# The opening of a fused attention and feed-forward kernel in another order, with side jobs moved between beats

### What does this kernel compute?

```python
def attn(x, w_qkv, w_ky, w_proj):              # x: (8, 512, 256), 16 heads of 16
    q, k, v = heads(x @ w_qkv.T); k_y = heads(x @ w_ky.T)
    L   = q @ k.T * 0.25;  L_y = q @ k_y.T * 0.25
    agg = sum(exp(clip(L_y, -15, 15)) * causal, -1) + 1e-6
    r   = log(abs(L) + 1e-6) - log(agg + 1e-6)
    w   = softplus(r) * causal
    A   = w / (sum(w, -1) + 1e-6)
    return merge(A @ v) @ w_proj.T
def ffn(x):                                    # 256 -> 1024 -> 1024 -> 1024 -> 256
    h = silu(x @ w1.T * s1) * (x @ w2.T * s2)
    h = gelu(h @ h1.T * c1);  h = gelu(h @ h2.T * c2)
    return h @ w3.T * s3
x = layernorm(x + attn(x));  x = layernorm(x + ffn(x))
```

### Which lines change?

Before the first slot: the x split runs as soon as x has landed, the first ky projection precedes the first q projection, and the latter goes to the accumulator bank; each kind of weight is put in order by an engine of its own (q on ACT, ky on DVE, k on POOL) and split by itself; the q weights are loaded and `q_stack` of unit 0 is written by ACT's DMA queue, the rest by SP's; the low halves of the first q and ky are made on DVE, not on POOL; four matmuls of zeros go to PE ahead of all. In the slots: at beats 0 and 3 the clip is made in two instructions, each followed by the `absolute` of its half; the x split moves from beat 0 of the second slot of a batch to beat 5 of the first; the division is cut in two parts, the second at beat 0 of the next slot; `turn` moves from beats 0 and 2 to 2 and 3; the norm's statistics are taken half by half at beats 5 and 3; the q projection is made in two pieces around `scores_w`; the second matmul of the value sums comes behind `scores_w`; the weight checks move from beats 0 to 3 to beats 0, 2, 3, 4; and the high part of `qc` is stacked without waiting for the low part.

```diff
...
+WARM = 4
+CHECK_BEATS = (0, 2, 3, 4)
+EARLY = (0, CHUNKS)
+CLIPS = (2, 3, 4, 6, 7, 8)
...
+        def clipped(k, t):
+            return CLIPS[-1] * k.index + CLIPS[t]
+        def check_step(t, check):
+            if not check or t not in CHECK_BEATS:
+                return None
+            s = CHECK_BEATS.index(t)
+            return s if (check != "first" or s > 0) and (check != "last" or s == 0) else None
         def y_pair(t, i):
...
+        def natural_order(n, kt, half):
+            m = slice(P * half, P * half + P)
+            return (w_in[:, kt, n, m].rearrange("p (q r d) -> p q r d", q=PAIRS, r=2),
+                    w_raw[:, kt, n, m].rearrange("p (r d q) -> p q r d", r=2, d=HD))
...
-            slot(Unit(0, 1), w=(3, 4, 5), before=(True, False), x=1)
+            slot(Unit(0, 1), w=(3, 4, 5), before=(True, False))
...
-            slot(Unit(1, 1), x=2, divide=0, check="first")
+            slot(Unit(1, 1), divide=0, check="first")
...
-                slot(Unit(j, 1), x=j + 1, divide=j - 1, norm=j - 2, check="mid")
+                slot(Unit(j, 1), divide=j - 1, norm=j - 2, check="mid")
...
         @block.sync
...
-            for n in range(3):
+            for n in (1, 2):
...
             def stack_qc(v, g):
+                reach_alone(sp, w_scores, BEATS * (v.index - 1) + CHUNKS * (g + 1), sp_passed)
+                reach_alone(sp, qc_hi_made, v.index + 1, sp_passed)
+                stack(qc_stack[g][:], 0, qc_hi, g, qc_stacked[g])
...
-                reach_alone(sp, w_scores, BEATS * (v.index - 1) + CHUNKS * (g + 1), sp_passed)
-                stack(qc_stack[g][:], 0, qc_hi, g, qc_stacked[g])
...
             def load_piece(k, s, check):
...
-                if check and check != "last":
-                    load_piece(k, 2, check)
...
-                    load_piece(k, 3, check)
+                    load_piece(k, 2, check)
...
+                if check and check != "last":
+                    load_piece(k, 3, check)
...
-            stack_q(Unit(0, 0), 0)
-            stack_ky(Unit(0, 0), 0)
+            sp.wait_ge(ky_hi_made, 1)
+            for order in range(2):
+                stack(ky_stack[0][:, order, :], order, ky_hi, 0, ky_stacked[0])
+            sp.wait_ge(ky_lo_made, 1)
+            for order in range(2):
+                stack(ky_stack[0][:, order, :], 1 - order, ky_lo, 0, ky_stacked[0])
...
-            q_rest(Unit(0, 0))
-            ky_rest(Unit(0, 0))
+            pool.wait_ge(kind_in[2], 16)
+            for kt in range(DT):
+                for half in range(2):
+                    nc.gpsimd.tensor_copy(*natural_order(2, kt, half)).then_inc(kind_made[2], 1)
...
         @block.scalar
         def _(act):
+            act.dma_start(w_raw[:, :, 0, :], a["w4"][:, :, 0, :]).then_inc(kind_in[0], 16)
...
-            def natural_order(n):
-                act.wait_ge(kind_in[n], 16)
-                for kt in range(DT):
...
-            def split_weights():
-                act.wait_ge(kind_made, 3 * 2 * DT)
-                nc.scalar.copy(w_hi[:], w_in[:, :, 0:2, :]).then_inc(w_hi_made, 1)
+            def split_weights(n):
+                act.wait_ge(kind_made[n], 2 * DT)
+                nc.scalar.copy(w_hi[:, :, n, :], w_in[:, :, n, :]).then_inc(w_hi_made, 1)
...
-                    if t == 0 and 3 in w and k.half == 1:
+                    if t == 0 and 3 in w:
...
-                    if t == 0 and x is not None:
-                        split_x(x)
+                    if t == 5 and next_x is not None:
+                        split_x(next_x)
...
-                    if t == 0 and output is not None:
-                        turn_keep(output, 0)
...
-                    if t == 2 and output is not None:
-                        turn_keep(output, 1)
+                    if t in (2, 3) and output is not None:
+                        turn_keep(output, t - 2)
...
-                    if t < STEPS and check and (check != "first" or t > 0) and (check != "last" or t == 0):
-                        piece_halve(k, t)
+                    if check_step(t, check) is not None:
+                        piece_halve(k, check_step(t, check))
...
-            natural_order(0)
-            natural_order(2)
...
-            split_weights()
-            q_keep(Unit(0, 0))
+            act.wait_ge(kind_in[0], 16)
+            for kt in range(DT):
+                for half in range(2):
+                    nc.scalar.copy(*natural_order(0, kt, half)).then_inc(kind_made[0], 1)
+            split_weights(1)
+            split_weights(0)
+            ky_keep(Unit(0, 0))
+            q_keep(Unit(0, 0), acc)
...
-            ky_keep(Unit(0, 0))
+            for place, half, made in ((0, q_hi, q_hi_made), (1, q_lo, q_lo_made)):
+                act.wait_ge(made, 1)
+                there, here = q_stack[0][place:P:2, :], half[0:64, :]
+                act.dma_start(there.bitcast(F32), here.bitcast(F32)).then_inc(q_stacked[0], 16)
...
+            nc.vector.memset(acc_copy[:], 0.0).then_inc(warm_made, 1)
...
-            def split_weights():
-                dve.wait_ge(w_hi_made, 1)
-                nc.vector.tensor_tensor(w_lo[:], w_in[:, :, 0:2, :], w_hi[:].bitcast(F32), ALU.subtract).then_inc(w_lo_made, 1)
+            def split_weights(n, place):
+                dve.wait_ge(w_hi_made, place)
+                nc.vector.tensor_tensor(w_lo[:, :, n, :], w_in[:, :, n, :], w_hi[:, :, n, :].bitcast(F32), ALU.subtract).then_inc(w_lo_made, 1)
...
+            def clip_half(k, t, i):
+                cols = CHUNK_COLS[t % CHUNKS]
+                reach(dve, exp_done, 2 * y_beat(k, t) + i + 1)
+                tiles = e_ring[:, t % E_RING, 2 * i:2 * i + 2, 0:cols]
+                nc.vector.tensor_scalar(tiles, tiles, math.exp(CLIP), math.exp(-CLIP), ALU.min, ALU.max).then_inc(e_clipped, 1)
+            def absolute(k, t, pairs=(0, 1)):
...
-                for i in range(2):
+                for i in pairs:
...
             def normalise(b):
+                add_base(b)
+                divide_sums(b)
+            def add_base(b):
...
-                reach(dve, att_step, start + 3)
+            def divide_sums(b):
+                sums = base_v[:].rearrange("p i h d -> p (i h) d")
+                reach(dve, att_step, ATT_STEPS * b + 3)
...
-                    if y:
-                        clip(k, t)
-                    if t in w:
-                        absolute(k, t)
-                    if t == 0 and x is not None:
-                        split_x(x)
+                    if y and t in w and t in EARLY:
+                        for i in range(2):
+                            clip_half(k, t, i)
+                            absolute(k, t, (i,))
+                    else:
+                        if y and t in EARLY:
+                            for i in range(2):
+                                clip_half(k, t, i)
+                        elif y:
+                            clip(k, t)
+                        if t in w:
+                            absolute(k, t)
+                    if t == 0 and output is not None:
+                        divide_sums(output)
...
-                        norm_statistics(nc, dve, norm, norm_tiles)
+                        norm_rows(nc, norm, 1, norm_tiles)
+                        norm_aggregate(nc, dve, norm, norm_tiles)
...
+                    if t == 5 and next_x is not None:
+                        split_x(next_x)
+                    if t == 5 and output is not None:
+                        reach(dve, res_made, 2 * output + 1)
+                        norm_rows(nc, output, 0, norm_tiles)
                     if t == 5 and divide is not None and not final:
-                        normalise(divide)
-                    if t < STEPS and check and (check != "first" or t > 0) and (check != "last" or t == 0):
-                        compare_piece(k, t)
-            natural_order(1)
+                        add_base(divide)
+                    if check_step(t, check) is not None:
+                        compare_piece(k, check_step(t, check))
+            dve.wait_ge(kind_in[1], 16)
+            for kt in range(DT):
+                for half in range(2):
+                    nc.vector.tensor_copy(*natural_order(1, kt, half)).then_inc(kind_made[1], 1)
...
-            split_weights()
+            split_weights(1, 1)
+            split_weights(0, 2)
+            dve.wait_ge(ky_hi_made, 1)
+            nc.vector.tensor_tensor(ky_lo[:], ky_full[:], ky_hi[:].bitcast(F32), ALU.subtract).then_inc(ky_lo_made, 1)
+            dve.wait_ge(q_hi_made, 1)
+            nc.vector.tensor_tensor(q_lo[:], q_full[0][:], q_hi[:].bitcast(F32), ALU.subtract).then_inc(q_lo_made, 1)
...
-                for kt in range(DT):
+                for kt in kts:
...
-                    nc.tensor.matmul(misc[:], hi, xq_hi[:, kt, :], start=kt == 0, stop=False)
-                    nc.tensor.matmul(misc[:], lo, xq_hi[:, kt, :], start=False, stop=False)
```

(99 more changed lines are left out.)

### What does the profiler show before the change?

One profiled execution on the slowest core, in us unless ns is written; L12 is line 12 of the kernel. 1 busy time (PEld: TensorE's weight loads), 2 busy tenths in 40 slices (PEclk: granted clock), 3 DMA queues, 4 the chain that ended last, 5 costly groups with the idle time before them and its releaser, 6 DMA issues.

```text
span 1289.2 us, 23940 instructions
## 1 busy us (share of the span) xinstructions
PE 1180.6 (92%) x8214; PEld 809.6 (63%) x8214; DVE 733.9 (57%) x1230; ACT 654.7 (51%) x963; POOL 199.7 (15%) x236
## 2 busy tenths in 40 slices
PE   2888989888989888986999999999999999999997
PEld 1444444443444444443788888888888888888886
DVE  1467759788787969676643534425444344353444
ACT  3678877888887888765412323224242241322411
POOL 1333223332333333320000000000000000000000
PEclk9999989999999999998999999999999999999999
DMA  4355755748565666437500000000100001000000
GB/s 140 71 139 131 197 149 165 206 127 228 149 200 147 196 163 186 101 83 244 222 17 33 17 33 0 33 16 9 40 1 33 16 0 44 5 16 33 0 33 17
DMA packets 62543, 117.27 MB, mean 91 GB/s; under 512 B 8992, under 2 KB 14624, under 8 KB 62496
## 3 DMA queue, kind: packets, MB, share of 16 engines
q1 hardware_dynamic: 62496, 116.64, 31.7%
HBM read 46.35 MB, written 19.92 MB: 51 GB/s over the span
## 4 chain that ended last, share of the span: by engine, by line
PE 53%; DVE 2%; issue 1%; DMA 0%; ACT 0%; POOLq 0%; DVEq 0%; POOL 0%; SPq 0%; ACTq 0%
PE score_banks L1193 51%; DVE w_ring L794 1%; PE score_banks L1079 1%; PE misc_bank L1173 1%; PE acc_bank L1107 0%; PE acc_bank L1187 0%; PE misc_bank L1187 0%; PE misc_bank L1138 0%; DMA qc_stack<-qc_lo 0%; PE misc_bank L1071 0%; PE misc_bank L1036 0%; PE misc_bank L1163 0%; DVE base_v L846 0%; DVE f_xt_lo L876 0%; ACT acc_copy L629 0%
## 5 line engine op out<-in xcount | busy, mean ns | idle before, releaser
L669 ACT ACTIVATE f_h_full<-score_banks,f_scales 128x512 f32<-128x512 f32 x128 | 87.3, 688 | 341.0 <-PE score_banks L1193 341.0
L794 DVE TENSOR_TENSOR w_ring<-score_banks,keep 128x1024 int32<-128x1024 int32 (+1 forms) x192 | 191.4, 1038 | 29.3 <-PE score_banks L1079 29.3
L1193 PE MATMUL score_banks<-f_ha_hi,f_w_all 128*128 128x512 f32 x512 | 204.1, 399 | 0.0
L1193 PE MATMUL score_banks<-f_hb_hi,f_w_all 128*128 128x512 f32 x512 | 203.7, 398 | 0.0
L1193 PE MATMUL score_banks<-f_hb_lo,f_w_all 128*128 128x512 f32 x512 | 201.5, 393 | 0.0
L1193 PE MATMUL score_banks<-f_ha_lo,f_w_all 128*128 128x512 f32 x512 | 200.8, 392 | 0.0
L600 ACT ACTIVATE w_ring<-w_ring 128x1024 f32<-128x1024 f32 (+1 forms) x192 | 176.3, 919 | 34.4 <-DVE w_ring L794 34.1
L593 ACT ACTIVATE e_ring<-score_banks 128x1024 f32<-128x1024 f32 (+1 forms) x192 | 158.0, 875 | 35.8 <-PE score_banks L1079 35.7
L785 DVE TENSOR_SCALAR e_ring<-e_ring 128x2048 f32<-128x2048 f32 (+1 forms) x96 | 101.0, 1052 | 112.8 <-ACT e_ring L593 112.7
L465 POOL TENSOR_SCALAR_AFFINE_SELECT e_ring<-e_ring 128x512 f32<-128x512 f32 (+1 forms) x96 | 78.5, 818 | 317.5 <-DVE e_ring L785 310.7
L969 DVE CAST f_ha_hi<-f_h_full 128x512 fp32r<-128x512 f32 x64 | 27.3, 426 | 160.5 <-ACT f_h_full L669 160.5
(11 more groups left out here) (130 smaller groups left out, 1747.2 us busy)
## 6 DMA issues: line engine op xcount, KB each, us to landing
piece<-in_wf SPq DMA_DIRECT2D x44, 256.0 KB, 2.9
wf_copy<-piece SPq DMA_DIRECT2D x44, 256.0 KB, 2.9
ky_stack<-ky_hi SPq DMA_DIRECT2D x64, 128.0 KB, 2.5
ky_stack<-ky_lo SPq DMA_DIRECT2D x64, 128.0 KB, 2.6
k_stack<-k_hi SPq DMA_DIRECT2D x64, 128.0 KB, 2.5
k_stack<-k_lo SPq DMA_DIRECT2D x64, 128.0 KB, 2.5
f_w_all<-wf_copy SPq DMA_DIRECT2D x2, 4096.0 KB, 25.3
f_x_turn<-x SPq DMA_DIRECT2D x9, 512.0 KB, 3.3
```

The source lines that it names most:

```text
L669: nc.scalar.activation(h_full[m % 2][:], f_bank[m % F_RING], ACT.Gelu, scale=scales[:, 1 + layer, m:m + 1]).then_inc(gelu_done, 1)
L794: nc.vector.tensor_tensor(w_ring[:, t % RING, 2 * i:2 * i + 2, 0:cols].bitcast(I32), pair_banks(w_pair(t, i), cols).bitcast(I32), keep[:, ...
L1193: mm = nc.tensor.matmul(out, left.bitcast(dt), right.bitcast(dt), start=first and n == 0, stop=last and n == 1)
```

### How long did it take before?

| | |
|---|---|
| median of 3 runs | 1290.53 us (1290.24 to 1292.38) |
| profiled execution | 1290.92 us, its span 1289.2 us |
| first attention scores on PE | 27.64 us from the span's start |
| first feed-forward matmul of the first layer | 613.45 us |
| PE busy, 300 to 400 us | 88.88 us of 100 |
| DVE busy, 300 to 400 us | 78.00 us of 100 |
| ACT busy, 300 to 400 us | 80.17 us of 100 |
| PE busy, 700 to 800 us | 100.00 us of 100 |
| mean granted TensorE clock | 0.991 of full |

### Faster or slower?

The edit saved 1.5% of the run time.

The changed kernel takes 1271.88 us (median of 4 runs, 1269.28 to 1275.38) against 1290.38 us before (4 runs, 1289.27 to 1292.38): ratio 0.985 (0.982 to 0.987). On a second chip it took 1271.31 us against 1291.04, ratio 0.986 (0.982 to 0.990).

A forecast was written before the change was run, and what follows sets the result against it. The prediction took the attention, the first 613 us, to be held by a serial opening chain and PE's waits in the slots. It summed 1290.5 - 8 (opening) - 8 (slots) = 1274.5 us and predicted 1275 us, range 1266 to 1285.

The forecast's parts named there:

- The opening was to give 8 us: Before the first scores: shorter weight splits and overlapped transfers put the last stack in place at about 19.5 us, 8 us gained.
- Everything behind was to shift with the opening: After the opening: all later work starts earlier by the opening's 8 us, since the slots are a chain of beats.
- The slots were to give 0.6 us each, 8 us: In the attention's slots: a net gain of 0.6 us for each of about 14 slots, 8 us.
- The three terms behind the sum: In the slots: early qc stacking about 0.7 us, clipping by halves up to 0.6 us, x split leaving crowded beat 0.
- Stacking qc's high part early and moving one weight piece behind it: In the slots: takes about 0.7 us, the time of making the low part, from the 1.03 us wait.
- Clipping by halves: In the slots: starts the first absolute up to 0.6 us earlier at two beats of six.
- The moved x split: In the slots: the x split leaves the crowded beat 0; no size of its own was given.
- two more instructions a slot and a second division part at beat 0: In the slots: extra DVE work standing against the gains, included in the net 0.6 us a slot.
- the wait that the list named first: In the slots: PE waits for banks that DVE's absolute frees, 38.5 us in 45 waits.

### Why was the prediction right?

**The main cause.** Two parts give the time. In the two profiles, 21.4 us apart, the opening brings the first scores forward from 27.64 to 18.48 us, 9.2 us, and the slots behind it take some 8.7 us less for the same work, since TensorE waits less between beats: a pair of slots in the loop went from 70.96 us on average to 69.65. A further 5.5 us are stretches at half clock in slots of the kernel before that have none in the changed kernel, 0.6 us lie in the feed-forward, and 2.6 us are lost at the end of the attention, at a lower granted clock. With only the slots changed the kernel took 1278.1 us beside 1288.3 before, with only the opening changed 1285.2 us, with both 1271.3 to 1271.9. With the x split, the division and the turning (the transposes of the finished batch's attention output) put back on their old beats, the changed kernel went from 1271.3 to 1277.0 us and a pair to 71.04 us, as long as before.

**The opening was to give 8 us: 9.2 us, close partly by luck.** The forecast had the first projection at 9.5 us (measured 9.34), the low half of q at 16.7 us (14.31) and the last stack in place at 19.5 us (18.48). Two steps were off, in opposite directions. The projections ran faster, 0.39 instead of 0.63 us a matmul, behind four matmuls of zeros that kept TensorE busy until 7.1 us; the forecast did not count them. And the last transfer took 4.1 us from its issue to the scores, not 2.8; why is open. Without the zeros the projections ran at 0.63 us again, the low half of q was ready at 16.5 us as forecast, and the first scores came at 21.6 us, which would have been a gain of 6.0 us. The Trainium skill ("TensorE: Matmul & The Clock Gate", section "What's actually happening") says that a clock gate sets the rate by how busy the engine has been recently, with 2.4 and 1.2 GHz as its two states; these two starts agree with it, at 0.23 and 0.43 us from matmul to matmul. One profile with the zeros in place had the slow rate all the same, so they don't ensure the fast one.

**Everything behind was to shift with the opening: this step failed.** With the opening alone, the last unit's value sums came 9.1 us earlier but the feed-forward only 6.1 us earlier, and the timed gain was 3.1 to 4.0 us. In its profile the same work at the end of the attention ran at a granted clock of 0.80 instead of 0.91 and took 42.6 instead of 39.5 us. The changed kernel pays this too: 42.1 us at 0.84. The forecast took no account of the clock. The timed executions bear this out: with the opening alone changed their median granted clock was 0.9825, that of the 16 of the kernel before beside them 0.987. In eight executions of the changed kernel, three at 0.983 to 0.984 took 1273.9 to 1275.5 us and five at 0.988 to 0.989 took 1269.3 to 1271.6; by this and the like spread of the kernel before, 0.0045 less clock costs 3 to 4 us, an estimate. Up to 3 us of the gap stay unexplained, as only one execution of each kernel has a trace. Why the new opening goes with a lower clock is open as well. A stretch of 6.8 us at half clock in a loop slot cost 3.0 to 3.5 us (a slot of 39.3 instead of 35.8 to 36.3 us). The Trainium skill ("TensorE: Matmul & The Clock Gate", section "Terms") puts the loss at the throttled time by the share of pulses withheld, here half, so 3.4 us; this trace agrees.

**The slots were to give 0.6 us each, 8 us: right in sum, wrong in its parts.** Between the first scores and the last value sums the two profiles differ by 14.2 us. Some 5.5 of these are stretches at half clock that the profile of before has and that of the changed kernel has not. Two, near 130 and 170 us, lie in slots of 34.4 and 39.8 us, and the same slots took 33.2 and 36.9 us with the opening alone changed, without such stretches. The third, of 3.4 us, lies in the last slot ahead of the last value sums (granted clock 0.95), where the same 297 matmuls were busy for 1.3 us more. The other 8.7 us are the slots' gain: the loop gave 1.3 us a pair, 0.65 us a slot. The last slot gave 1.5 us beside the clock's part, of which 1.0 went when the clip was made whole again and none when the three side jobs went back.

The three terms behind the sum came out otherwise. Stacking qc's high part early and moving one weight piece behind it were to take 0.7 us from a wait of 1.03 us: with the high part late again a pair stayed at 69.66 us and the wait stayed away, so the early stacking did not remove it; the moved weight piece is a candidate, not tried alone. Clipping by halves was to bring up to 0.6 us at two beats of six: undone, a pair grew by 0.22 us. The moved x split was named in a few words, the division only as a cost, and the turning not at all: put back together, the three cost 1.39 us a pair. Then TensorE waited 16.3 instead of 9.0 us in 300 us of the loop for ACT's copy of the sums and 3.7 us more for its copy of the value sums, and not for DVE's absolute. That number holds for this kernel's order, in which the value sums are copied later than before. What the q projection in two pieces, the later second matmul of the value sums, the norm's halves and the moved weight checks are worth was not tried.

**New waits.** Of the 22.4 us that TensorE waited for absolute and for qc in 300 us of the loop, 3.2 were left, but its whole idle time fell only from 34.6 to 26.1 us, since it now waits 9.0 us for the copy of the sums. The prediction allowed for such giving back only on DVE, as two more instructions a slot and a second division part at beat 0, not on ACT.

**The total.** 1275 us forecast, 1271.9 measured. By the two profiles the opening gave 1.2 us more than thought and the slots 0.7 us more, clock stretches of the profile before another 5.5 us, the feed-forward 0.6, and the end took 2.6 us back. The medians are 18.5 us apart, not 21.4, since the profiled execution of the changed kernel was 2.0 us faster than its median and that of the kernel before 0.5 slower. That the forecast of the total came so close is in part luck: its parts were off in both directions, and the clock, with which this kernel's time differs by 4 to 5 us from one execution to the next, was left out.

### What carries over to other kernels?

Where a schedule is a chain of beats, look at which short copies of a helper engine (here ACT's copy of the sums) stand behind movable jobs in the same beat; in this loop putting three such jobs back cost 1.39 us a pair, undoing the split of the instruction ahead of the wait that the list named first 0.22 us. That split cut its wait by 9 us in 300 and 6 of them came back as another wait: the length of a wait is not what its removal is worth. An earlier start is not an earlier end: follow the lead mark by mark, and compare the granted clock of windows with the same count of instructions. Before one reads a few us into an edit, check whether the edited stretch moved, and compare executions at a like clock: with qc stacked late the kernel lost 4.5 us by the medians and 1.8 us at a like clock, and a pair of slots in the loop kept its length.

### What was not expected of the hardware?

Kernels that differ in one small edit had half-clock stretches in other places: 10.2 us from 55.8 us on with qc stacked late, none there in both profiles of the changed kernel. The length of the attention's end differed as well: the same 266 or 267 matmuls took 39.1 to 39.5 us in it at a clock of 0.91, 42.1 to 42.7 us at 0.80 or 0.84, and 44.3 to 44.9 us at 0.81, so the clock's mean alone doesn't give the length. And four matmuls of zeros, 5.45 us of an otherwise idle engine, brought the first scores forward by 3.1 us; without them the kernel took 7 us more, of which 3.5 lay in two later places that held longer stretches at half clock.
